# A graph network on one core: an earlier release of scattered rows, and transfers of 125-row tiles in two parts

**Profile.** How to read it: one execution, slowest core, us unless ns; L and a number is a source line. 1 busy time by engine, 2 the same in 40 slices (tenths; PEclk the granted TensorE clock), 3 DMA queues, 4 the chain that set the end, 5 groups by cost and what they waited for, 6 DMA issues and landing times. The chain is left out here.

```text
span 4187.5 us, 105568 instructions
## 1 busy us (share of the span) xinstructions
PE 2724.7 (65%) x35364; PEld 2317.5 (55%) x35364; DVE 2724.8 (65%) x5976; ACT 1370.5 (33%) x4059; POOL 2366.0 (57%) x2008
## 2 busy tenths in 40 slices
PE   0455555555656457777877777877737777777773
PEld 0344343344434246667766766766737777677673
DVE  3876676677667454544554454554478888888887
ACT  0443333333334211111110111111136666666662
POOL 1266776777667635555555555655545555555552
PEclk9975555555555578888998888988968788888886
DMA  4543343333342277777878778877646666666663
GB/s 178 185 154 125 124 157 121 139 139 140 139 127 90 84 267 285 285 280 283 294 277 296 273 270 299 293 274 288 234 163 225 213 222 215 214 219 214 218 221 96
DMA packets 228041, 871.37 MB, mean 208 GB/s; under 512 B 89156, under 2 KB 148420, under 8 KB 182787
## 3 DMA queue, kind: packets, MB, share of 16 engines
q1 hardware_dynamic: 166914, 728.89, 48.8%
q10 hardware_dynamic: 9696, 96.89, 5.8%
q0 software_dynamic: 51232, 42.56, 3.4%
HBM read 670.80 MB, written 197.52 MB: 207 GB/s over the span
## 5 line engine op out<-in xcount | busy, mean ns | idle before, releaser
L705 POOL DMA_INDIRECT slot_table<-w_pay,w_slot x1568 | 1773.3, 1131 | 1166.2 <-PEq L1217 509.6
L1219 PE MATMUL pL<-p_parts,p_adj 128*128 128x144 bf16 x12250 | 978.9, 242 | 350.8 <-issue 241.3
L1219 PEld LDWEIGHTS pL<-p_parts,p_adj 128*128 128x128 bf16 x12250 | 891.5, 106 | 433.2 <-issue 429.3
L1031 PE MATMUL pA<-ohk,ohb 128*128 128x98 bf16 x3200 | 359.1, 275 | 550.3 <-ACT adj L1067 370.1
L1031 PEld LDWEIGHTS pA<-ohk,ohb 128*128 128x128 bf16 x3200 | 257.5, 131 | 680.8 <-ACT adj L1067 430.4
L1587 ACT ACTIVATE h_all<-c_rows,c_ac 128x48 f32<-128x48 f32 x2401 | 561.1, 323 | 66.6 <-DVE c_ac L1556 66.6
L1067 ACT ACTIVATE adj<-pA 128x392 bf16<-128x392 f32 x800 | 368.5, 494 | 539.5 <-remote 297.1
L1463 POOL TENSOR_TENSOR c_msg<-c_msg 128x637 f32<-128x637 f32 x196 | 232.8, 1188 | 481.1 <-DVE c_msg L1525 481.1
L792 ACT ACTIVATE w_hid<-w_pH,b1c 96x512 f32<-96x512 f32 x196 | 133.7, 682 | 919.7 <-PE w_pH L740 487.9
L1662 PE MATMUL cG<-c_tabp,c_ohT 128*128 128x81 bf16 x7056 | 369.6, 222 | 4.2 <-DVE c_msg L1525 2.6
L1662 PEld LDWEIGHTS cG<-c_tabp,c_ohT 128*128 128x128 bf16 x7056 | 346.1, 112 | 5.2 <-DVE c_msg L1525 3.1
(11 more groups left out here) (277 smaller groups left out, 3266.5 us busy)
## 6 DMA issues: line engine op xcount, KB each, us to landing
p_adj<-adj_table SPq DMA_DIRECT2D x250, 1568.0 KB
c_lanes<-lane_table SPq DMA_DIRECT2D x150, 768.0 KB, 6.7
adj_table<-adj ACTq DMA_DIRECT2D x50, 1568.0 KB
c_rows<-slot_table SPq DMA_DIRECT2D x255, 255.0 KB, 3.9
slot_table<-zero SPq DMA_DIRECT2D x42, 1249.5 KB
c_lanes<-lane_table SPq DMA_DIRECT2D x50, 832.0 KB
w_attr<-in_edge_attr_dram SPq DMA_DIRECT2D x49, 640.0 KB
slot_table<-w_pay,w_slot POOLq DMA_INDIRECT x1568
```

What stands on the lines that cost most here:

```text
L705: pool.indirect_dma_start(slotT, bass.IndirectOffsetOnAxis(ap=slot[:, t:t + 1], axis=0), pay[:, t, :], None, bounds_check=SLOTS - 1, oob_i ...
L1031: m = nc.tensor.matmul(pA[:, n % 2, j * KG:(j + 1) * KG], ohb[:, b % OB, g * (PT // 2) + j, :], ohk[:, b % OB, g * (PT // 2) + j, :])
L1219: x_ = nc.tensor.matmul(pL[:, half, o * H3:(o + 1) * H3], adj[:, q, n * P:(n + 1) * P], parts[:, n, :, :].rearrange("p t f -> p (t f)"), s ...
```

**Old kernel.**

| | before |
|---|---|
| median of three runs | 4159.2 us (4145.7 to 4161.9) |
| profiled execution, its own time | 4189.5 us |
| span of the profile | 4187.5 us |
| mean granted clock of TensorE | 0.763 |
| TensorE, VectorE, ScalarE, GpSimd busy | 65%, 65%, 33%, 57% |
| `setup` and `index_edges` | 0 to 157 us |
| `adjacency` | 157 to 1481 us |
| `propagate` | 1481 to 3070 us |
| `convolve` and the end | 3070 to 4187 us |

**Task.**

```python
# layer 0: five steps of propagation with self loops
w = dinv[row] * dinv[col]                      # dinv = 1 / sqrt(in-degree + 1)
for _ in range(5):
    m = segment_sum(w[:, None] * h[row], col)
    h = 0.2 * m + 0.8 * x
x = layernorm(x + h)
# layer 1: gated messages, summed by src
gate = silu(edge_attr @ W1.T + b1) @ W2.T + b2         # edge_attr: E x 40
gate = gate + sum(emb[type[src]] * (emb[type[dst]] @ adaptW.T), -1)
cw = where(dist < 6, 0.5 * (cos(pi * dist / 6) + 1), 0)
msg = gate * x[dst] * (cw * node_vec[dst])[:, None]
agg = segment_sum(msg, src) / clip(segment_sum(node_vec[dst], src), 1e-8)
x = layernorm(x + (layernorm(x + agg) * gamma + beta))
```

**Change tried.** There are two edits. In `scatter`, the wait for the landing of the group before and the release behind it move from behind the eighth scatter of a group to ahead of its fourth, before that scatter's wait for a turn. And each transfer of a 125-row tile in `setup` and `index_edges` is issued as two, rows 0 to 111 and rows 112 to 124 (to 123 for `dst` and `src`, whose last row has a transfer of its own as before), with the semaphore counts to match.

```diff
@@ scatter
                     for t in range(a, b):
+                        if t == a + 3:
+                            v = (q - 1) % MC
+                            n = 16 * (chunks[v][1] - chunks[v][0])
+                            pool.wait_ge(s_sc[v], w * n + n)
+                            pool.sem_inc(s_free, 1)
                         if before_each:
                             before_each(t)
                         pool.indirect_dma_start(slotT, bass.IndirectOffsetOnAxis(ap=slot[:, t:t + 1], axis=0), pay[:, t, :], None,
                                                 bounds_check=SLOTS - 1, oob_is_err=False).then_inc(s_sc[q], 16)
-
-                    v = (q - 1) % MC
-                    n = 16 * (chunks[v][1] - chunks[v][0])
-                    pool.wait_ge(s_sc[v], w * n + n)
-                    pool.sem_inc(s_free, 1)
@@ edges_in (SPW = 112, SP_ = 125)
                                     for tile, table, s in ((dst_sb, dst, s_edges[0]), (src_sb, src, s_edges[1])):
-                                        act.dma_start(tile[0:SP_ - 1, :], bass.AP(table.tensor, 0, [[ST, SP_ - 1], [1, ST + HALO]])).then_inc(s, 16)
+                                        for a, b in ((0, SPW), (SPW, SP_ - 1)):
+                                            act.dma_start(tile[a:b, :], bass.AP(table.tensor, a * ST, [[ST, b - a], [1, ST + HALO]])).then_inc(s, 16)
                                         act.dma_start(tile[SP_ - 1:SP_, 0:ST], table[E - ST:E].rearrange("(o n) -> o n", o=1)).then_inc(s, 16)
-                                    act.dma_start(ew[:, :], edge_weight.rearrange("(p j) -> p j", p=SP_)).then_inc(s_edges[2], 16)
+                                    for a, b in ((0, SPW), (SPW, SP_)):
+                                        act.dma_start(ew[a:b, :], edge_weight.rearrange("(p j) -> p j", p=SP_)[a:b, :]).then_inc(s_edges[2], 16)
@@ index_edges, SP
                         for n in range(SH):
-                            sp.dma_start(shifted[n, 0:E].rearrange("(p j) -> p j", p=SP_), key_sb[:, n * AL:n * AL + ST]).then_inc(s_edge, 16)
+                            to = shifted[n, 0:E].rearrange("(p j) -> p j", p=SP_)
+                            sp.dma_start(to[0:SPW, :], key_sb[0:SPW, n * AL:n * AL + ST]).then_inc(s_edge, 16)
+                            sp.dma_start(to[SPW:SP_, :], key_sb[SPW:SP_, n * AL:n * AL + ST]).then_inc(s_edge, 16)
...
-                        sp.dma_start(cwT.rearrange("(p j) -> p j", p=SP_), cw[:, :]).then_inc(s_st, 16)
+                        for a, b in ((0, SPW), (SPW, SP_)):
+                            sp.dma_start(cwT.rearrange("(p j) -> p j", p=SP_)[a:b, :], cw[a:b, :]).then_inc(s_st, 16)
```

More of the change, by code:

```diff
@@ L62, in gnn @@
     SP_ = 125
+    SPW = 112
+    assert 0 < SPW < SP_ - 1
     ST = E // SP_
@@ L411, in zero_first @@
                         act.wait_ge(s_z, 1)
-                        act.wait_ge(s_edge, 16 * (SH + 1))
+                        act.wait_ge(s_edge, 16 * (2 * SH + 1))
                         for n in range(DG):
@@ L436, in _ @@
                             sp.dma_start(degT.rearrange("(c l d) -> l c d", l=P, d=GR), degp[:, :, :]).then_inc(s_degT, 16)
-                        sp.wait_ge(s_st, 16)
+                        sp.wait_ge(s_st, 32)
                     @block.gpsimd
@@ L448, in _ @@
                         pool.wait_ge(s_at, 1)
-                        pool.wait_ge(s_edge, 16 * (SH + 1))
+                        pool.wait_ge(s_edge, 16 * (2 * SH + 1))
                         for n in range(QC):
@@ L498, in _ @@
                     def _(dve):
-                        dve.wait_ge(s_dst, 32)
-                        dve.wait_ge(s_src, 32)
+                        dve.wait_ge(s_dst, 48)
+                        dve.wait_ge(s_src, 48)
                         nc.vector.scalar_tensor_tensor(key_sb[:, :], dst_sb[:, :], 13, src_sb[:, :], ALU.logical_shift_left,
@@ L545, in _ @@
                         nc.vector.memset(zero[:, :], 0.0).then_inc(s_z, 1)
-                        dve.wait_ge(s_ew, 16)
+                        dve.wait_ge(s_ew, 32)
                         cut(dve)
```

**Effect.** Run time went down by 1.1%.

The changed kernel takes **4110.7 us** (median of 4 runs, 4108.4 to 4112.7) where the kernel before took 4158.5 us beside it (4 runs): a ratio of **0.989, 95% interval 0.987 to 0.991**. The forecast was 4119 us, in a range of 4098 to 4146. The profiled execution took 4108.4 us (span 4106.8), so it stands for its median, while the one of before was 30 us above its own.

A forecast was written before the change was run, and what follows sets the result against it. No engine was full; at the start the key writes, on five of sixteen DMA engines, carried the path. Terms -41.6 (start) + 1 (release) = -40.6, rounded to -40, from the median 4159.2 gave 4119 us, range 4098 to 4146.

The forecast's parts named there:

- Which wait ends last at the start: At the start, the 8 key writes (6.4 MB) were said to carry the path, GpSimd idling 59.8 us until they end.
- Engines by row count: Key writes: engines are the largest number up to 16 dividing the rows, 5 for 125, 16 for 112.
- Rival A: Key writes: the split does nothing, five engines not stemming from row count, parts running in turn; 4160 us, chance 0.06.
- The loads, x = 3 us: Start: split loads of dst, src and weights let the small loads land sooner, by 3 us, at most 9.
- My 20 us for the key writes: Key writes: 16 us at 404 GB/s plus 4 for start and landing, instead of 60.
- The chain that decides behind the writes: VectorE's own chain, not the gathers, ends the wait: lists (L584) start at 57.1 instead of 98.7, gain 41.6 us.
- The release: Adjacency and propagate: earlier release gains 0; new wait ahead of scatter 4 loses at most 2.5 us per group, mostly absorbed.
- my 1 us for it: Stage ends where GpSimd works alone: the release's new wait lies bare, costing 0 to 10 us, taken as 1.
- Rival B: Adjacency: the release was the unnamed releaser of VectorE's 150.8 us; TensorE regains up to 17.0 us; 4102 us, chance 0.08.
- Rival D: Adjacency: wait ahead of scatter 4 makes GpSimd the bound, losing 10 us per window against 6.4 slack; 4205 us, chance 0.05.
- my two cases: TensorE's clock drop, about 250 us: stays at its time, winning up to 9.5 us, or follows the work, 0 (taken).
- The 9.5 us that I allowed: Adjacency: most that could be won if TensorE's clock drop stays at its time while work comes 41 us earlier.

The follow-up runs named there:

- the two other cuts: Kernel before with only the key writes cut, in 64 and 61 rows (4259.5 us) or 100 and 25 rows (4157.8 us), against 4182.8 us before.
- split_only: Kernel before with all transfers split and the release left behind the eighth scatter: 4112.3 us, ratio 0.991 to the kernel before.
- the pair on one chip: Repeats of the changed kernel (4141.3 us, ratio 0.990) and of the splits with the release behind the eighth scatter (4143.0 us, ratio 0.989).
- after_2: The changed kernel once more, on another chip: 4141.3 us, ratio 0.990 to the kernel before.
- release_only: Kernel before with the release moved ahead of the fourth scatter, all transfers whole: 4144.5 us, ratio 0.998 to the kernel before.
- keys_64: Kernel before with only the key writes cut, in 64 and 61 rows: 4259.5 us against 4182.8 us before on that chip.
- fills_held: Changed kernel with ScalarE's ten zero fills held until the first five gathers have landed: ratio 0.990 to the kernel before.
- split_2: Kernel before with all transfers split, release behind the eighth scatter, once more: 4143.0 us, ratio 0.989 to the kernel before.
- release_first: Changed kernel with the release and its wait ahead of a group's first scatter instead of the fourth: 4372.9 us, ratio 1.046 to the kernel before.

**Why the prediction was right.**

**Which wait ends last at the start: right up to the first gather.** The key writes carried the path. Taking 38 us out of them moved the lists by 36.9 us, the first one-hot by 38.7 and the time by 47.8.

**Engines by row count: right.** The forecast of a share near 1 and "about 20 us" for the writes was measured at 0.99 and 22.2. Rival A fell with the first window, and the two other cuts bear the rule out. The share of 0.32 was read as the keys' own, though; in the first 20 us ScalarE's type tables were 0.91 of the 2.58 MB.

**The loads, x = 3 us: the mis-sized term.** L266 moved by 4.9 us, inside the 0 to 9. But the split of the loads has a second effect that I had not priced: with the loads cut, ScalarE's type tables are off the engines before the key writes start, and the writes take 6 to 8 us less (that the tables are the whole cause is argued, see above). By themselves the split loads bring 10 us. My 20 us for the key writes, at 404 GB/s as if nothing else ran, held only because the loads were split too; with whole loads it was 28.2.

**The chain that decides behind the writes: wrong.** I let VectorE's own chain end the wait (57.1); it was done at 55.4, and the gathers landed at 61.8. They took 18.4 us, not the 12.6 that I carried over, so the gain there was 36.9 and not 41.6. The fills can't be all of it, as they ran beside the gathers in the kernel before too. The rows split the 18.4 us in two. Issuing the first five gathers took GpSimd 9.2 us (43.34 to 52.51) where it was 6.2 (86.13 to 92.34): single ones take 2.3 to 2.5 us instead of 0.95 to 1.18. Their landing behind that took 9.3 us, where it was 6.4. In the kernel before VectorE stood idle beside the gathers (1.25 of 10 us busy), now it works (8.91 of 10), and the cutoff table, which was written 20 us ahead of them, is now written beside them. The second I had named and priced at 0. With the fills held back the issue is still long, 8.2 us, and the landing is short, 5.4; in `split_only`, fills running, they are 8.2 and 6.7. So what lengthens the issue comes with the earlier start and not with the fills; that it is VectorE's work is a coincidence in time that no run tested. At the lists my sum was thus 4.7 us too good, and at the first one-hot (38.7 for 40.6) 1.9; that the time fell by more than either is not this part's doing.

**The release: 0 right, its cost covered, but partly by luck.** The new wait is the one forecast, ahead of the fourth scatter, and it came out of GpSimd's idle time for turns, which kept 102.5 of 153.3 us. But I had allowed 2.5 us per group at most, from landings of up to 7.3 us, and took 3.9 us in adjacency, which costs nothing. The longest wait in adjacency is this:

```profile
994.40 0.98 POOL L715 DMA_INDIRECT slot_table<-w_pay,w_slot  x1 [0.30 <-issue]
...
998.26 0.98 POOL L715 DMA_INDIRECT slot_table<-w_pay,w_slot  x1 [0.30 <-issue]
1004.08 0.98 POOL L715 DMA_INDIRECT slot_table<-w_pay,w_slot  x1 [4.85 <-DMA slot_table<-w_pay,w_slot]
```

The last scatter of the group before starts at 994.40, and the fourth of the next one at 1004.08: a landing of some 9.4 us, and in the six other real waits it is 7.8 to 8.5. What kept this harmless is that it met only 7 of adjacency's 96 groups: at 2.5 to 4.8 us each, four such waits in every window would have exceeded the slack of 6.4 us. That these landings are so rare stood in no row that I had, and what sets them apart was not tried.

The tail of adjacency (last eviction to last scatter) is 23.1 us where it was 23.8: my 1 us for it was nothing. Rival B had a true core: an early release takes a part of the unnamed waits (207.0 to 142.7 us in the pair on one chip). But they lie in VectorE's slack, and TensorE's waits for one-hots did not fall. Rival D described the right mechanism, with the loss of 10 us per window that it named; three scatters of 1.28 us ahead of the wait keep it away in 89 of 96 groups. Without them it costs 4.6%. So there is an edge on either side: three scatters later than before cost 19 us, three earlier than in the change 190 us over before.

**Clock: neither of my two cases.** The granted clock of the changed kernel fell 26 us behind the first one-hot (118:144 at 1.00, 144:200 at 0.53), whereas before it stood at 0.96 between 200 and 250 us, 43 to 93 us behind the first one-hot. The change isn't what moved it: `after_2`, the same kernel, kept 1.00 there. And little hangs on it. Beside the row 144:200 of the changed kernel above, these are the same 56 us of the stage in `after_2` and, at the same distance from the first one-hot, in the kernel before:

```profile
144.00:200.00 56.00, 41.37 (x281) 28.60 (x279) 51.61 (x112) 30.65 (x66) 25.36 (x20) 1.00 0.47 181
```

```profile
183.20:239.20 56.00, 38.93 (x273) 27.46 (x274) 51.11 (x110) 28.22 (x61) 27.69 (x23) 1.00 0.48 183
```

At the lower level (1.2 GHz) TensorE got through 284 matmuls, at the higher one (2.4 GHz) through 281 and 273. The 9.5 us that I allowed came from comparing two stretches with different work (4.3 and 3.3 matmuls per us).

**The stages behind.** I subtracted from the median, and that was right to do. In the profiled pair the span shrank by 80.7 us, of which adjacency gave 21 and propagate 19. But one kernel differs by as much between its executions: adjacency and propagate last 1303 and 1570 us in the first profile of the changed kernel, 1328 and 1590 in `after_2`, and 1325 and 1590 in the kernel before. With the release at either place adjacency lies between 1292 us (`release_only`) and 1328 (first one-hot to the start of propagate). So no shortening of a stage is shown. What is left beyond the forecast's 40 us, 8 us in the first comparison, is within what repeats differ by (ratios of 0.989 and 0.990 for the change, 0.991 and 0.989 for the splits); that the forecast missed by so little is partly luck, since the first one-hot moved by 1.9 us less than my sum and the median by 8 more.

**What to carry to other kernels.**

Count the engines that a transfer keeps busy before anything else: a DMA share of 0.32 meant five of sixteen here, and where the cut is decides: at 112 rows it gained 30 us, at 64 it lost 77. A transfer that is made faster also frees the engines for what stands on other queues; ask of a load not only when its reader can start but what it keeps from running. And of a wait that is moved up a queue, ask how much work of that queue lies between it and what it waits for: three scatters hid it in 89 of 96 groups, none made GpSimd the bound.

**What the runs showed of the hardware that I had not expected.**

- A queue that the waiting engine doesn't wait for can lengthen its wait: 0.99 MB of ScalarE's type tables beside the key writes go with 28.2 us where 0.05 MB go with 22.2.
- Rows of 6400 B go out at 26 GB/s in a transfer of 61 rows, at 131 in one of 125, at some 350 in transfers of 112 and 13. While the 61 rows are out, the 64 rows of the next write don't use the fifteen idle engines; the rows of `keys_64` show them in a burst of 2 us every 16 us only. It is the issue that is held: SP's issue of one 64-row write lasts from 49.27 to 63.62 us, and the burst comes at 64 to 66. What holds it was not tried.

```profile
49.27 14.35 SPq L428 DMA_DIRECT2D edge_table<-key_sb  x1
...
65.74 14.44 SPq L428 DMA_DIRECT2D edge_table<-key_sb  x1
```

- The exchange between TensorE and ScalarE at 80 us is uneven: VectorE waits 5.96 us for it in `fills_held`, 1.16 in the change and 2.50 in `after_2`, 3.71 in `split_only` and not at all in `split_2`, with the same instructions; what sets this was not tried.
- The landing of a group's last scatter varies: in the window shown of `release_first` it keeps the next group back by 2.2 to 2.4 us in three groups and by 4.3 us in the fourth (3.5 to 5.0 us from that scatter's start), in the changed kernel it reaches 7.8 to 9.4 us in 7 of 96 groups. The scatters that cover it there reach to 5.1 us (4 x 1.28).
